# Vision tower with a 16-expert layer: loads, statistics and routing reordered, and the expert loop's gate and up products in one run

### Which function is being tuned?

```python
# tokens: 32 images, 36 patches of 16*16*3 = 768 values, D = 192
h = layernorm(patches, ln1) @ W + b
h = concat([cls, layernorm(h, ln2)], 1) + pos            # (32, 37, 192), n = 1184 tokens
# convolution along the 37 tokens, kernel K from a diagonal state space
vand = exp(dA[:, :, None] * ell);  K = einsum('dn,dnl->dl', C * B_bar, vand)
h = h + ifft(fft(layernorm(h)) * fft(K)).real
# 16 experts, each takes its own top 148 tokens
x = layernorm(h)
scores = sigmoid(x @ gate_weight.T)
topk_score, topk_ids = top_k(scores.T, 148)
xg = x[topk_ids]
out = (silu(xg @ Wg.T) * (xg @ Wu.T)) @ Wd.T * topk_score  # 192 -> 768 -> 192
y = zeros.at[topk_ids].add(out)
h = h + y + shared_expert(x)                               # 192 -> 384 -> 192
```

### Which lines change?

The loads are reordered; three tiles' patch statistics are done on ScalarE; the second normalisation goes through ScalarE and wide VectorE operations; coefficient products move to VectorE, constants of the routing to the start of GpSimd; lists are made for 2, 4, 4, 4 and 2 experts; gate and up of an expert run without a break but for the next expert's transposes; TensorE's steps are written out instead of looped; GpSimd's scatter lags by four experts in place of three.

```diff
-GX = 4
+LISTS = [(0, 2), (2, 6), (6, 10), (10, 14), (14, 16)]
+BASE_BANK = [4, 5, 1, 3]
+SCORE_BANK = [1, 3, 5]
+ACT_STATS = 8
...
 # SyncE
             load_xk(0)
+            sp.dma_start(vec[:, :, :], lnw).then_inc(ld_w, 16)
+            sp.dma_start(Wr[:, :, :], W.rearrange("(c p) d -> p c d", p=P)).then_inc(ld_w, 16)
             load_xk(1)
...
 # GpSimd: bo, trib, idb, iota2, gw8, Rv[0:2] are made before the first
 # inv_std instead of after the convolution; in inv_std
+                if whole:
+                    own(g_.tensor_scalar(ve[:, k, a:b], mv[k][:, a:b, 1], EPS, None, ALU.add))
+                    own(g_.tensor_scalar(nmu[:, k - 1, a:b], mv[k][:, a:b, 0], -1.0, None, ALU.mult))
...
-            for e in range(2, E + 3):
+            for e in range(2, E + 4):
                 if e < E:
-                    pool.wait_ge(s["idx_done"], e // GX + 1)
+                    pool.wait_ge(s["idx_done"], list_of(e) + 1)
                     pool.wait_ge(s["xg_T"], e - 1)
                     gather(e)
-                if e == 3:
+                if e == 4:
                     pool.wait_ge(s["base_st"], 16 * 6)
-                if e >= 3:
-                    scatter(e - 3)
+                if e >= 4:
+                    scatter(e - 4)
...
 # ScalarE
+            for t in range(ACT_STATS, NT):
+                a_(scrap[:, t - ACT_STATS, :], xtile(t), ACT.Identity, scale=-1.0 / PD,
+                   accum_out=nm[:, 0, t:t + 1]).then_inc(s["mean_done"], 1)
+            for t in range(ACT_STATS, NT):
+                a_(scrap[:, t - ACT_STATS, :], xtile(t), ACT.Square, bias=nm[:, 0, t:t + 1],
+                   accum_out=ssq[:, t:t + 1]).then_inc(s["ssq_done"], 1)
...
+            normalise(1, *GROUPS[0], "rs2", 1, "n2_done")
...
             def step(e, k, last=False, group=None):
                 silu(e, 0)
+                silu(e, 1)
+                if not last:
+                    gathered(e + 1, 1 - k)
                 if group is not None:
                     evac_lists(group)
                 copy_rest(e - 1, 1 - k)
-                if not last:
-                    gathered(e + 1, 1 - k)
-                silu(e, 1)
...
 # VectorE, tokens(g)
-                for t in range(a, b):
-                    own(v.scalar_tensor_tensor(h[:, t, :], h[:, t, :], mv[1][:, t, 0:1], w2m,
-                                               ALU.subtract, ALU.mult))
-                dve.wait_ge(s["rs2"], g + 1)
+                dve.wait_ge(s["n2_done"], b)
+                own(v.tensor_tensor(h[:, a:b, :], h[:, a:b, :], w2m.unsqueeze(1).to_broadcast([TP, b - a, D]),
+                                    ALU.mult))
                 own.settle()
-                for t in range(a, b):
-                    own(v.scalar_tensor_tensor(h[:, t, :], h[:, t, :], rs[:, 1, t:t + 1], bp,
-                                               ALU.mult, ALU.add))
+                own(v.tensor_tensor(h[:, a:b, :], h[:, a:b, :], bp.unsqueeze(1).to_broadcast([TP, b - a, D]),
+                                    ALU.add))
...
-            tokens(2)
+            tokens(2, with_stats=False)
             dve.wait_ge(s["kf_done"], 1)
             products(0)
+            stats(*GROUPS[2], 2, "mv3_done")
             products(1)
...
             choice(0)
+            for t in range(1, 5):
+                base_add(t)
+            read_idx(0)
             choice(1)
...
 # TensorE
-            pe.wait_ge(s["sc_out"], 3)
-            for t in range(NT):
-                n = columns(t)
-                mm = t_.transpose(bank[7][0:n, t * E:(t + 1) * E], S[0:E, t * NP:t * NP + n], ident[0:E, 0:E])
...
 # (now score_rows(), in the ninth round, with base_product(0) behind it)
-            for t in range(NT):
-                mm = t_.matmul(oa, oneb[:, :], gtb[:, t:t + 1, :].to_broadcast([NP, NT, E]), start=False,
-                               stop=(t == NT - 1))
+            t_.matmul(oa, oneb[:, :], gts[:, :].unsqueeze(1).to_broadcast([NP, NT, E]), start=False,
+                      stop=True).then_inc(s["a_ps"], 1)
...
+            def gate_up(k, next_gath=None):
+                w = ring[:, k, :]
+                for f in range(FT):
+                    G, U = bank[2 * (f // 3)], bank[2 * (f // 3) + 1]
+                    t_.matmul(G[:, c], w[:, WG + a:WG + a + P], xgT[:, k, 0, :], ...)
+                    t_.matmul(U[:, c], w[:, WU + a:WU + a + P], xgT[:, k, 1, :], ...)
+                if next_gath is not None:
+                    pe.wait_ge(gath[1 - k], next_gath)
+                    xpose_part(1 - k, 0)
+                for f in range(FT):
+                    t_.matmul(G[:, c], w[D2:P, a:a + P], xgT[D2:P, k, 1, :], ...)
+                    mm = t_.matmul(U[:, c], w[0:D2, a:a + P], xgT[0:D2, k, 0, :], ...)
+                    if f % 3 == 2:
+                        mm.then_inc(s["gu_done"], 1)
+                if next_gath is not None:
+                    xpose_part(1 - k, 1).then_inc(s["xg_T"], 1)
...
                 pe.wait_ge(s["xgT_done"], e + 1)
                 pe.wait_ge(ld_gu[k], gu_ready)
-                pe.wait_ge(s["h_done"], e * 2 - 1)
-                gate_up(k, 0)
+                pe.wait_ge(s["h_done"], e * 2)
+                gate_up(k, next_gath)
...
-                if not last:
-                    xpose(1 - k, next_gath)
-                gate_up(k, 1)
...
-            with pe.Fori(3, E // 2 - 1) as i:
+            for i in range(3, E // 2 - 1):
...
 # last expert: down(14) first, then its two halves of gate and up, then down(15)
+            down_rows(0, 0, FT, o=6)
+            down_rest(0, 0, FT, r=4).then_inc(s["o_done"], 1)
+            gate_up_half(1, 0)
+            gate_up_half(1, 1)
```

More of the change, by code:

```diff
@@ L72 @@
 SLEN = 3 * FS + FST * D
-C_ID = 0
-C_OFF = C_ID + P
+C_OFF = 0
 C_SIG = C_OFF + NSLOT
 C_MAG = C_SIG + 1
-C_BO = C_MAG + 1
+C_ID = C_MAG + 1
+C_BO = C_ID + P
 C_SCL = C_BO + P
@@ L100, with list_of @@
 XK = [(0, 2), (2, 4), (4, 8), (8, 9), (9, NT)]
+ACT_STATS = 8
+def list_of(e):
+    return [a <= e < b for a, b in LISTS].index(True)
 def columns(t):
@@ L352, in _ @@
                              h[c:e, NT - 1, :]).then_inc(s["base_st"], 16)
[L353 to L357, removed]
-                        "o p w -> (o p) w")).then_inc(ld_gu[k], 16)
-                    sp.wait_ge(s["o_done"], i * 2 + k + 1)
-                    sp.dma_start(ring[:, k, WD:WLEN], Wexp[bass.ds(i * 2 + k + 2, 1), :, WD:WLEN].rearrange(
-                        "o p w -> (o p) w")).then_inc(ld_wd[k], 16)
+            sp.wait_ge(s["gu_done"], 2)
+            sp.dma_start(ring[:, 0, 0:WD], Wexp[2, :, 0:WD]).then_inc(ld_gu[0], 16)
+            with sp.Fori(0, E // 2 - 2) as i:
+                for k in (1, 0):
+                    e = i * 2 + 2 - k
+                    sp.wait_ge(s["gu_done"], i * 4 + 6 - 2 * k)
+                    sp.dma_start(ring[:, k, 0:WD], Wexp[bass.ds(e + 2, 1), :, 0:WD].rearrange(
+                        "o p w -> (o p) w")).then_inc(ld_gu[k], 16)
+                    sp.wait_ge(s["o_done"], e)
+                    sp.dma_start(ring[:, 1 - k, WD:WLEN], Wexp[bass.ds(e + 1, 1), :, WD:WLEN].rearrange(
+                        "o p w -> (o p) w")).then_inc(ld_wd[1 - k], 16)
+            sp.wait_ge(s["gu_done"], 2 * (E - 2))
+            sp.dma_start(ring[:, 1, 0:WD], Wexp[E - 1, :, 0:WD]).then_inc(ld_gu[1], 16)
+            for e in (E - 3, E - 2):
+                sp.wait_ge(s["o_done"], e)
+                sp.dma_start(ring[:, (e + 1) % 2, WD:WLEN], Wexp[e + 1, :, WD:WLEN]).then_inc(ld_wd[(e + 1) % 2], 16)
         @block.gpsimd
@@ L394, in _ @@
             g_.tensor_tensor(c(3), c(3), c(4), ALU.add).then_inc(s["co_done"], 1)
+            pool.wait_ge(ld_c, 32)
+            own(g_.tensor_copy(bo[:, :], cst[:, C_BO:C_BO + P]))
+            own(g_.tensor_copy(trib[:, :], cst[0:NP, C_TRI:C_TRI + NP]))
+            own(g_.tensor_copy(idb[:, :], ident[0:NP, 0:NP]))
+            own(g_.tensor_copy(iota2[:, :, :], cst[0:NP, C_IOTA:C_IOTA + CAP].unsqueeze(2).to_broadcast([NP, CAP, 2])))
+            pool.wait_ge(ld_g, 16)
+            own(g_.tensor_copy(gw8[:, :, :, :], gws[:, :, :].unsqueeze(2).to_broadcast([P, 2, REP, E])))
+            g_.tensor_copy(
+                Rv[:, :, :, 0:2], cst[0:NP, C_TOK:C_TOK + 2 * NT].rearrange("p (t k) -> p t k", k=2)
+                .unsqueeze(2).to_broadcast([NP, NT, E, 2])).then_inc(s["pool_const"], 1)
             inv_std(0, *GROUPS[0], "stats1", "rs1", shift=False)
@@ L398, in _ @@
             inv_std(0, *GROUPS[1], "stats1", "rs1", shift=False)
[L399 to L403, removed]
-            own.settle()
[L405 to L411, removed]
+            inv_std(1, *GROUPS[0], "mv2_done", "rs2")
+            pool.wait_ge(s["ssq_done"], NT - ACT_STATS)
+            own(g_.tensor_scalar(ve[:, 0, ACT_STATS:NT], ssq[:, ACT_STATS:NT], 1.0 / PD, EPS, ALU.mult, ALU.add))
+            own.settle()
+            g_.tensor_tensor(rs[:, 0, ACT_STATS:NT], ve[:, 0, ACT_STATS:NT], half[:, ACT_STATS:NT],
```

(179 more changed lines are left out.)

169 lines of the change are left out of this document (94 added, 75 removed).

### What did one profiled run look like?

The page is one execution under the profiler, slowest core; times in us unless marked ns, Lnnn a source line. Parts: engine busy times, 40 slices in busy tenths (PEclk is TensorE's granted clock), DMA queues, the critical chain, the costliest instruction groups (busy, mean ns, idle before and its releaser), DMA issues.

```text
span 306.4 us, 7359 instructions
## 1 busy us (share of the span) xinstructions
PE 251.3 (82%) x3085; PEld 195.8 (64%) x3085; DVE 148.1 (48%) x378; ACT 88.1 (29%) x214; POOL 135.7 (44%) x143
## 2 busy tenths in 40 slices
PE   0779916469858999679799999989999999999960
PEld 0779915124424434467588888878888888888850
DVE  1499999994980588664534442122212122122120
ACT  2994103240344433100022322322312323232120
POOL 4023651235772444200652556644466555452352
PEclk9999985556995999987999999999999999999995
DMA  7999547000111000001217778766888777777311
GB/s 230 302 327 346 172 144 320 8 0 0 46 46 36 0 0 0 1 2 56 80 34 244 212 234 242 192 188 209 236 245 230 201 214 236 247 215 221 91 17 15
DMA packets 17403, 44.72 MB, mean 146 GB/s; under 512 B 2874, under 2 KB 11188, under 8 KB 15332
## 3 DMA queue, kind: packets, MB, share of 16 engines
q1 hardware_dynamic: 12468, 40.08, 40.6%
q0 software_dynamic: 4352, 3.64, 7.8%
q10 hardware_dynamic: 560, 0.67, 0.8%
HBM read 40.67 MB, written 3.71 MB: 145 GB/s over the span
## 4 chain that ended last, share of the span: by engine, by line
PE 61%; DVE 25%; DMA 4%; issue 4%; POOL 3%; POOLq 1%; ACT 0%; SPq 0%; DVEq 0%; ACTq 0%
PE bank L1162 10%; PE fw L1144 10%; PE fw L1151 9%; PE fw L1146 8%; PE bank L1135 4%; DVE st L657 3%; DMA ring<-in_xtok 3%; DVE st L667 3%; PE bank L1095 3%; PE bank L1171 3%; DVE RA L841 2%; PE fw L1042 2%; PE fw L1040 2%; PE bank L977 2%; PE fw L1041 2%
## 5 line engine op out<-in xcount | busy, mean ns | idle before, releaser
L482 POOL DMA_INDIRECT out<-co,idn x32 | 48.5, 1515 | 60.3 <-DVE co L889 47.9
L881 DVE TENSOR_TENSOR conv<-conv,fw 128x444 f32<-128x444 f32 x32 | 19.8, 618 | 77.7 <-ACT conv L603 77.7
L473 POOL DMA_INDIRECT co<-x3d,idm x32 | 33.9, 1058 | 31.7 <-DVE scs L860 18.6
L1144 PE MATMUL fw<-conv,ring 128*128 128x148 f32 x192 | 43.2, 306 | 0.6 <-ACT conv L598 0.6
L1146 PE MATMUL fw<-conv,ring 128*128 128x148 f32 x192 | 39.8, 289 | 0.0
L603 ACT ACTIVATE conv<-fw 128x444 f32<-128x444 f32 x32 | 17.3, 542 | 69.7 <-PE fw L1153 69.7
L378 POOL TENSOR_TENSOR rs<-ve,half 112x4 f32<-112x4 f32 (+3 forms) x15 | 15.6, 1041 | 45.2 <-DVE ve L674 26.3
L1162 PE MATMUL bank<-ring,conv 128*32 128x192 f32 x768 | 34.6, 328 | 0.0
L1151 PE MATMUL fw<-conv,ring 64*128 64x148 f32 x192 | 32.6, 303 | 0.0
L1153 PE MATMUL fw<-conv,ring 64*128 64x148 f32 x192 | 32.6, 303 | 0.0
L1144 PEld LDWEIGHTS fw<-conv,ring 128*128 128x128 f32 x192 | 29.7, 189 | 3.5 <-issue 2.3
(11 more groups left out here) (165 smaller groups left out, 416.5 us busy)
## 6 DMA issues: line engine op xcount, KB each, us to landing
ring<-in_Wexp SPq DMA_DIRECT2D x16, 1152.0 KB, 5.8
ring<-in_Wexp SPq DMA_DIRECT2D x16, 576.0 KB, 3.8
RA<-in_xT SPq DMA_DIRECT2D x2, 1344.0 KB, 16.8
ring<-in_xtok SPq DMA_DIRECT2D x2, 672.0 KB, 10.1
ring<-in_xtok SPq DMA_DIRECT2D x1, 1344.0 KB, 17.9
RA<-in_xT SPq DMA_DIRECT2D x1, 1008.0 KB, 19.2
wsh<-in_Wsh SPq DMA_DIRECT2D x1, 864.0 KB, 15.4
x3d<-u SPq DMA_DIRECT2D x5, 168.0 KB, 2.1
```

The costliest lines, as they stand in the source:

```text
L473: g_.indirect_dma_start(out=xg[0:n, e % 2, hf, :], out_offset=None, in_=x3d, in_offset=row_list(idm[0:n, e, hf:hf + 1])).then_inc(gath[e % ...
L482: g_.indirect_dma_start(out=out_rows, out_offset=row_list(idn[0:n, e, hf:hf + 1]), in_=ob[0:n, e % 2, hf, :], in_offset=None, compute_op=A ...
L881: v.tensor_tensor(hT[:, k, 3 * hf:3 * hf + 3, :].rearrange("p f c -> p (f c)"), sg[:, hf, :], bank[2 * hf + 1][:, 0:3 * CAP], ALU.mult).th ...
L1144: t_.matmul(G[:, c], w[:, WG + a:WG + a + P], xgT[:, k, 0, :], start=(f == 0), stop=False, skip_group_check=True)
```

### What were the times without the change?

| | |
|---|---|
| median of 3 runs | 308.08 us (306.9 to 308.46) |
| profiled execution | 308.43 us, span 306.4 us |
| busy: PE, PEld, DVE, ACT, POOL | 251.3, 195.8, 148.1, 88.1, 135.7 us |
| mean granted clock of TensorE | 0.917 |
| first gate product | 153.5 us after the start |
| one expert step, from one down product to the next | 226.93 to 235.70 us: 8.77 us |
| last two scatters: issue of the pair before, its landing, next issue | 292.20, 297.05, 297.58 us |

### What was predicted before the run?

No single engine was taken to bound the kernel: VectorE the front, TensorE and VectorE the routing, TensorE the experts. Savings of 6 + 3 + 4.5 + 8 + 8 = 29.5 us gave 278.6 us, forecast as 280 us, range 272 to 290 us.

### Did it help?

Faster: a run takes 9.2% less time than it did.

The changed kernel takes 279.77 us (278.4 to 281.73) against 308.27 us, here the median of four runs: a ratio of 0.908, with a 95% interval of 0.900 to 0.915. Runs more than 1.5% above the fastest of their kernel belong to a slower state, are left out of ratios and intervals, and where the trace is of such a run its time is given. The profiled execution took 279.7 us, its span is 277.8 us, and TensorE's mean granted clock is 0.944 where it was 0.917.

What follows compares the result with a forecast made beforehand.

Steps and rivals of the forecast that it cites:

- The tail: End of the kernel: stays as it was, the last scatter waiting for the one before, whose pair takes 5.4 us.
- Front and handover to the convolution: VectorE's start, relieved of statistics and scaling work: about 6 us; first convolution products ahead of the last statistics: 3 us.
- patches ahead of the weights: Loads at the front: token patches land before the weights, worth about 1.5 us.
- Scores: Stretch of 10.00 us waiting for GpSimd's constants: early constants, first chunk moved ahead, transposes out of the way, 4.5 us.
- Routing: Routing to the first expert, 25.00 us: one one-hot table, one count matmul, shorter lists ahead, about 8 us.
- Experts: Expert steps of 8.77 us: fewer matmul shape changes, 0.12 us each, 0.6 us a step, 8 us over some 14 steps.
- The strongest way to end slower: Expert steps: per-tile work delays VectorE, GpSimd's gathers and scatters exceed the step, 1 us each, about 312 us; slower 0.01.
- the sum of 29.5 us: Whole kernel: savings of 6 + 3 + 4.5 + 8 + 8 us, giving 278.6 us.

### Why was the prediction right in sum and wrong in two of its terms?

The main cause of the outcome, 28.5 us less, is two groups of savings on the path and one loss behind it. Before the first expert the path became 22.2 us shorter (first gate product at 131.35 instead of 153.51 us). In the experts TensorE became 11.2 us shorter, chiefly as each full step fell from 8.77 to 7.97 us. The tail gave 4.7 us back.

- **Front and handover to the convolution, said 6 and 3 us, measured 9.0 us.** VectorE is the limit there: with three tiles' statistics put back on it the first addition of the convolution came 3.6 us later and the first gate product 3.4 us later, though that kernel as a whole took 280.63 us, 0.9 us more. One part was too high: patches ahead of the weights let the first statistics begin 3.7 us earlier (7.91 for 11.60 us), but VectorE then waited 1.58 us for the next patches, and by the first embedded tiles the lead was 0.8 us, not 1.5 us.
- **Scores, said 4.5 us with the score transposes in it, measured 4.7 us up to the first count,** and 1.9 us more in the ten rounds, whose first no longer waits for the score transposes. Making the constants early is the cause: with them late the stretch took 12.3 instead of 6.8 us. That is more than GpSimd's copies and one chunk cost, since TensorE idled and then worked at a granted clock of 0.72. At the lower level of the clock, 1.2 GHz or 0.50 granted, a pair of score products took up to 1.69 us; at 0.95 to 1.00 granted, the level of 2.4 GHz, it took 0.82 to 0.90 us. The Trainium skill, "TensorE: Matmul & The Clock Gate", section "What you observe", shows bf16 matmuls 107 ns apart at the start of a run and 56 ns apart later; the trace agrees, with 1.69 against 0.90 us.
- **Routing, said 8 us, measured 6.6 us.** With lists of four, the first base product on the path and eleven count matmuls the stretch was 26.16 us instead of 19.74 us. The three were put back together, so which of them gave less than the forecast counted stays open.
- **Experts, said 8 us, measured 11.2 us: the step that was mis-sized.** The forecast took 0.12 us for a change of matmul shape and thus 0.6 us a step, though its own rows showed 0.15 us of idle time at each. It is 0.80 us a step for about five changes fewer, 0.16 us each. With the old sequence of shapes in an otherwise unchanged expert part the step was 8.77 us again, so the joining of the halves gave nothing by itself. The Trainium skill, "TensorEngine Tiling (Array Packing)", section "Key Properties", says that changing the tiling mode drains TensorE; the 0.15 us of idle time at each change of height agree with that, while the rows show none where only the width changes, from the down product's 32 columns to its 20.
- **The tail, said to stay, grew by 4.7 us: the step that failed.** The forecast saw that a scatter waits for the one before, and took 5.4 us for a pair, from a pair that ran after the last weights had been loaded. It called that the time from issue to landing; the rows give 4.85 us to the landing and 5.38 us to the next issue. It missed two things. The new lists cover experts 0 to 5 ahead of the loop, where the old ones covered 0 to 7, so GpSimd's gather for expert 6 waits 6.41 us for the third list, and the next scatter stands behind that gather. And a late scatter meets the weight loads: in the changed kernel late pairs landed 4.8 to 8.7 us after their second issue, where a pair without such traffic landed after 2.85 us. With 1.9 us for the two issues that is about the 7.97 us of a step, so a late scatter stayed late; with the old sequence of shapes, at 8.77 us a step, the last scatter started 1.0 us behind TensorE's end. With the third list made one step earlier the kernel took 274.33 us and the last scatter started 1.0 us behind TensorE; with weights cut short it took 274.43 us and 1.7 us. With the earlier list and the full weights the pairs landed after 2.8 to 4.4 us. Either of the two taken away takes the loss away, so both are needed. The changed kernel itself took 274.95 us in one of eight runs, of which there is no trace. The Trainium skill, "DMA: Bandwidth & Descriptors", section "Queues, rings and completion order", says that a DMA engine takes turns between queues packet by packet, which would lengthen a scatter in this way; the runs show the lengthening, not the turns.
- **The strongest way to end slower, GpSimd exceeding the shorter step, came in part.** GpSimd's gathers and scatters did become the chain from 226 us on, but TensorE never waited for a gather, thanks to the scatter lagging four experts: with three, TensorE waited for gathers six times, steps were up to 9.84 us long and the kernel took 282.63 us. The price that the forecast named, about 312 us, does not follow from its numbers: 1 us a step over some 14 steps on top of 278.6 us is about 293 us.

That the sum of 29.5 us came so near is in part luck: the experts' surplus of 3.2 us and the 1.9 us in the rounds nearly cancelled the tail's 4.7 us and the routing's missing 1.4 us.

### What carries over to other kernels?

When one engine's queue serves both the inputs of later work and the outputs of earlier work, ask of every wait in it what stands behind: a list made one step too late cost nothing to the products and 5.4 us at the end. Group matmuls by their height inside a step before looking for waits to remove, and judge a saved stage by the tail too: putting the old routing back cost 6.4 us ahead of the experts and only 0.5 us in the whole, because its longer lists also put the scatters on time.

### What did the runs show of the hardware that was not expected?

- A change of matmul height (128, 64 or 20 rows) costs TensorE 0.15 us of idle time and about 0.16 us in all: 0.80 us a step for five of them, with the same matmuls in another sequence.
- A scatter pair landed 2.85 us after its second issue behind the last weight load, and between 4.8 and 8.7 us after it beside the weight loads of the changed kernel. There the scatters of experts 2 to 13 started 3.2 to 6.4 us behind their down products, where 1.3 us is on time; with light weights they were near it again after two.
- With the scatter three experts behind and issued ahead of the next gather, the gathers in the chain landed 4.9 to 6.4 us after their second issue; in the changed kernel gathers took 2.2 to 6.6 us.
